# Aligned-attention block on one core: normalisations and turns placed per batch inside the neighbouring stages

## What was changed

- The context is split into three bf16 parts (a float32 matmul with the identity, then subtractions of the kept part, with ScalarE copying each part out of PSUM) before the 0/1 products; `on` is bf16, and each float32 product becomes three bf16 products into the same PSUM tile.
- Per batch, beneath the products of the next batch: VectorE takes the statistics and the first normalised rows, GpSimd works out both inverse deviations by powers, ScalarE forms the doubly normalised rows, TensorE turns them, ScalarE keeps them and SyncE spills them.
- The rotation of q and k takes four wide VectorE instructions per half step in place of ten.
- Projection, residual sum, layer norm, turning, logits, routing and scatter run per batch as extra rounds of self-attention, at fixed units after the batch's last step, with a tail of 70 units after the last step for the last batch.
- The quantisation and turning of the FFN weights move into the experts' stage, whose ring of expert weights goes from 4 to 3 and whose PSUM ring goes from 4 to 3; the cross-attention mask comes in halves.

```diff
+        high = sb("ctx_high", [P, B * KT * D], BF16)
+        small = ctxT[:, :, :, :].rearrange("p b h s -> p (b h s)").bitcast(BF16)
+        part = [high[:, :], small[:, 0:B * KT * D], small[:, B * KT * D:2 * B * KT * D]]
...
+        on = [sb(f"on{i}", [P, S], BF16) for i in range(3)]
...
+        flat, pieces = ctx.rearrange("p n d -> p (n d)"), B * KT * D // 512
+        def total(b, jt):
+            return ps[b % 2 * 2 + jt // 2][:, jt % 2 * D:(jt % 2 + 1) * D]
...
+                for b in range(B):
+                    sp.wait_ge(hkept, DH * (b + 1))
+                    sp.dma_start(hT_d[b], hT[:, b % 2, :, :]).then_inc(spilled[b % 2], 16)
...
+                for b in range(B):
+                    q, n = slice(b * QT, (b + 1) * QT), 9 * b + 1
+                    pool.wait_ge(averaged, QT * (b + 1))
+                    ts(v1[:, q], mv[:, q, 1], EPS, None, ALU.add).then_inc(mathed, 1)
+                    pool.wait_ge(mathed, n + 1)
+                    tt(r1[:, q], v1[:, q], half[:, :], ALU.pow).then_inc(mathed, 1)
+                    pool.wait_ge(mathed, n + 2)
...
-                        i = nc.vector.scalar_tensor_tensor(x_sb[:, t, :], ps[b % 2 * QT + jt][:, 0:D], gate[:, 0:1],
+                        i = nc.vector.scalar_tensor_tensor(x_sb[:, t, :], total(b, jt), gate[:, 0:1],
                                                            x_sb[:, t, :], ALU.mult, ALU.add)
                     i.then_inc(added, 1)
+                    dve.wait_ge(added, b + 1)
+                    for t in range(b * QT, (b + 1) * QT):
+                        nc.vector.bn_stats(stats[:, t, :], x_sb[:, t, :]).then_inc(stated, 1)
+                    for t in range(b * QT, (b + 1) * QT):
+                        dve.wait_ge(stated, t + 1)
+                        nc.vector.bn_aggr(mv[:, t, :], stats[:, t, :]).then_inc(averaged, 1)
+                def rows(b):
+                    dve.wait_ge(mathed, 9 * b + 3)
+                    for t in range(b * QT, (b + 1) * QT):
+                        nc.vector.tensor_scalar(y_sb[:, t, :], x_sb[:, t, :], mv[:, t, 0:1], r1[:, t:t + 1],
+                                                ALU.subtract, ALU.mult).then_inc(rowed, 1)
...
@@ -721,7 +795,10 @@
                                                    below[n % 2][:, :], ALU.is_ge, ALU.mult).then_inc(lit, 1)
                     if n >= KT and n % KT == 3:
                         add(n // KT - 1)
+                    if n >= KT and n % KT == 6:
+                        rows(n // KT - 1)
                 add(B - 1)
+                rows(B - 1)
...
+                def keep_part(n, i):
+                    if i:
+                        act.wait_ge(lessened, less_of(n, i))
+                    else:
+                        act.wait_ge(raised, n + 1)
+                    nc.scalar.copy(part[i][:, n * 512:(n + 1) * 512], ps[4 + n % 4][:, :]).then_inc(copied, 1)
+                for m in range(pieces + 2):
+                    for i in range(3):
+                        if 0 <= m - i < pieces:
+                            keep_part(m - i, i)
...
+                for b in range(B):
+                    act.wait_ge(mathed, 9 * (b + 1) + 1)
+                    if b >= 2:
+                        act.wait_ge(hturned, DH * (b - 1))
+                    for t in range(b * QT, (b + 1) * QT):
+                        nc.scalar.activation(hn[:, t % (2 * QT), :], x_sb[:, t, :], ACT.Identity, bias=off[:, t:t + 1],
+                                             scale=r12[:, t:t + 1]).then_inc(named, 1)
+                    if b >= 2:
+                        act.wait_ge(spilled[b % 2], 16)
+                    for h in range(DH):
+                        act.wait_ge(hturned, DH * b + h + 1)
+                        nc.scalar.activation(hT[:, b % 2, h, :], ps[4 + b % 2 * 2 + h][:, :], ACT.Identity,
+                                             bias=vecs[:, 1, h:h + 1], scale=vecs[:, 0, h:h + 1]).then_inc(hkept, 1)
...
+                pe.wait_ge(ctx_in, 16)
+                def raise_ctx(n):
+                    if n >= 4:
+                        pe.wait_ge(copied, copy_of(n - 4, 2))
+                    nc.tensor.matmul(ps[4 + n % 4][:, :], ident[:, :], flat[:, n * 512:(n + 1) * 512], start=True,
+                                     stop=True).then_inc(raised, 1)
+                def lessen_ctx(n, i):
+                    pe.wait_ge(copied, copy_of(n, i - 1))
+                    nc.tensor.matmul(ps[4 + n % 4][:, :], minus[:, :], part[i - 1][:, n * 512:(n + 1) * 512], start=False,
+                                     stop=True, skip_group_check=True).then_inc(lessened, 1)
+                for m in range(pieces + 2):
+                    if m < pieces:
+                        raise_ctx(m)
+                    for i in (1, 2):
+                        if 0 <= m - i < pieces:
+                            lessen_ctx(m - i, i)
                 pe.wait_ge(shaped, RB)
                 pe.wait_ge(taken, 32 * B)
                 for i in range(2):
                     nc.tensor.transpose(ps[i][:, 0:B * KT], turned[i][:, :], ident[0:B * KT, 0:B * KT]).then_inc(flipped, 1)
-                pe.wait_ge(ctx_in, 16)
+                pe.wait_ge(copied, 3 * pieces)
...
+                def turn(b):
+                    pe.wait_ge(named, QT * (b + 1))
+                    if b >= 2:
+                        pe.wait_ge(hkept, DH * (b - 1))
+                    for h in range(DH):
+                        for t in range(QT):
+                            last = nc.tensor.transpose(ps[4 + b % 2 * 2 + h][:, t * P:(t + 1) * P],
+                                                       hn[:, b % 2 * QT + t, h * P:(h + 1) * P], ident[:, :])
+                        last.then_inc(hturned, 1)
                 for n in range(B * KT):
                     b, t = n // KT, n % KT
                     pe.wait_ge(lit, n + 1)
                     if t == 0 and b >= 2:
                         pe.wait_ge(added, b - 1)
                     for jt in range(QT):
-                        last = nc.tensor.matmul(ps[b % 2 * QT + jt][:, 0:D], on[n % 3][:, jt * P:(jt + 1) * P],
-                                                ctx[:, n, :], start=(t == 0), stop=(t == KT - 1))
+                        for i in range(3):
+                            last = nc.tensor.matmul(total(b, jt), on[n % 3][:, jt * P:(jt + 1) * P],
+                                                    part[i][:, n * D:(n + 1) * D],
+                                                    start=(t == 0 and i == 0 and jt % 2 == 0),
+                                                    stop=(t == KT - 1 and i == 2), skip_group_check=True)
                     last.then_inc(summed, 1)
+                    if n >= KT and t == KT - 1:
+                        turn(b - 1)
+                turn(B - 1)
...
+                for at in tail:
+                    heads.fill(pe, at)
...
+    def behind(self, b):
+        return (b + 1) * NG * self.units + 6
+    def mask_rounds(self):
+        kinds = ((0, "oturn", 0), (1, "oturn", 1), (5, "oproj", 0), (7, "oproj", 1), (22, "hturn", 0), (24, "hturn", 1),
+                 (27, "logit", 0), (53, "cum", 0))
+        return [(self.behind(b) + r, None, (kind, b, i)) for b in range(B) for r, kind, i in kinds]
...
     def load(self, sp):
         for b in range(B):
+            if b == 1:
+                sp.wait_ge(self.zeroed, 1)
+                for q in range(NEXP * CAP // (8 * P)):
+                    sp.dma_start(self.after.xs[q * 8 * P:(q + 1) * 8 * P, :].rearrange("(p r) k -> p r k", p=P),
+                                 self.zeros[:, :, :]).then_inc(self.cleared, 16)
+                for ex in range(self.after.weights.early):
+                    self.after.weights.load(sp, ex)
...
-        for i, (part, table) in enumerate(((0, 1), (1, 0), (0, 0), (1, 1))):
-            for c in range(2):
-                j = nc.vector.tensor_tensor(self.tmp[:, i, c, :, :], src[:, :, c, part * hw:(part + 1) * hw],
-                                            self.rope[:, table, th, :], ALU.mult)
-        j.then_inc(self.rotated, 1)
+        pairs, tmp = src[:, :, 0:2, :], [self.tmp[:, i, :, :, :] for i in range(2)]
+        def both(table):
+            return ap_of(table, 0, [table.ap[0], table.ap[1], [0, 2], table.ap[2]])
+        nc.vector.tensor_tensor(tmp[0], pairs, both(self.rope[:, 1, th, :]), ALU.mult)
+        nc.vector.tensor_tensor(tmp[1][:, :, :, 0:hw], pairs[:, :, :, hw:HD], both(self.rope[:, 0, th, 0:hw]), ALU.mult)
+        nc.vector.tensor_tensor(tmp[1][:, :, :, hw:HD], pairs[:, :, :, 0:hw], both(self.rope[:, 0, th, hw:HD]),
+                                ALU.mult).then_inc(self.rotated, 1)
         eng.wait_ge(self.rotated, n)
         nc.vector.nop().then_inc(self.freed["dve"], 1)
-        nc.vector.tensor_tensor(self.qr[:, :, th, 0:hw], self.tmp[:, 0, :, :, :], self.tmp[:, 1, :, :, :], ALU.subtract)
```

(146 more changed lines are left out.)

471 lines of the change are left out of this document (246 added, 225 removed).

## What the kernel has to compute

```python
x = x + tanh(g_xattn[0]) * dtw_align(ctx_1024, layernorm(x))   # 0/1 span matrix of a DTW path, times the context
h = layernorm(x)                                               # no gain
h = h + attend(layernorm(h) * ln1_g + ln1_b) @ Wproj            # causal, 16 heads of 16, rotary q and k
f = layernorm(h) * ln2_g + ln2_b
gates = softmax(f @ Wgate); top 2 of 8 experts, capacity 512 rows each, positions by a running count
moe = sum over the two experts of gate * (gelu(f @ W1 + b1) @ W2 + b2)
x = x + tanh(g_ffn[0]) * (h + moe)
x = x + tanh(g_xattn[1]) * cross_attention(layernorm(x), ctx_1024, mask)
x = x + tanh(g_ffn[1]) * fp4_ffn(layernorm(x))                 # weights and activations quantised in blocks of 16
```

## Baseline

| | |
|---|---|
| median of three runs | 2267.08 us (2266.83 to 2270.08) |
| profiled execution | 2269.12 us, its span 2266.4 us |
| granted TensorE clock, mean of the span | 0.851 of full speed |
| TensorE busy in the span | 72% |
| VectorE busy in the span | 68% |
| ScalarE busy in the span | 41% |
| GpSimd busy in the span | 6% |

### Profiler output for the unedited kernel

The page is one execution under the profiler, slowest core; times in us unless marked ns, Lnnn a source line. Parts: engine busy times, 40 slices in busy tenths (PEclk is TensorE's granted clock), DMA queues, the critical chain, the costliest instruction groups (busy, mean ns, idle before and its releaser), DMA issues. The chain is left out here.

```text
span 2266.4 us, 36045 instructions
## 1 busy us (share of the span) xinstructions
PE 1638.9 (72%) x11506; PEld 932.5 (41%) x11568; DVE 1542.9 (68%) x6730; ACT 923.9 (41%) x1768; POOL 135.4 (6%) x164
## 2 busy tenths in 40 slices
PE   5865600197363888887329999489999999995898
PEld 3643400044352555544315667223333333323565
DVE  4699999899765888883550111487777777744897
ACT  1444431263001566664113111146666667662332
POOL 2000000000000000000150000302010000000000
PEclk8966555598686899998559999689999999997999
DMA  3211110236001000000534320904132221101000
GB/s 114 76 54 57 61 61 29 65 105 230 1 24 48 11 11 2 11 2 1 203 142 159 116 77 19 178 1 103 24 66 67 42 47 24 24 1 39 1 19 19
DMA packets 92867, 132.19 MB, mean 58 GB/s; under 512 B 11784, under 2 KB 69698, under 8 KB 91294
## 3 DMA queue, kind: packets, MB, share of 16 engines
q1 hardware_dynamic: 84468, 109.76, 17.2%
q10 hardware_dynamic: 5168, 12.85, 1.5%
q0 software_dynamic: 3072, 7.53, 1.3%
HBM read 87.57 MB, written 43.40 MB: 58 GB/s over the span
## 5 line engine op out<-in xcount | busy, mean ns | idle before, releaser
L1292 ACT ACTIVATE xam_exp<-xam_s 128x512 f32<-128x512 f32 x512 | 300.1, 598 | 183.8 <-PE xam_s L1158 135.7
L1124 PE MATMUL xam_s<-xa_kT,xa_qT 96*128 96x512 bf16 x512 | 201.7, 395 | 31.0 <-DVE xam_max L1219 25.5
L1219 DVE CUSTOM_DVE_ANT_0 xam_junk<-xam_s,xa_mask_q 128x512 bf16<-128x512 f32 x256 | 170.3, 688 | 68.1 <-PE xam_s L1124 67.9
L1219 DVE CUSTOM_DVE_ANT_0 xam_junk<-xam_s,xf_mask_q 128x512 bf16<-128x512 f32 x256 | 169.1, 688 | 60.4 <-PE xam_s L1124 59.2
L1155 PE MATMUL xam_s<-xa_qT,xa_kT 99*128 99x512 bf16 x512 | 196.3, 383 | 10.5 <-ACT xam_exp L1292 10.3
L1158 PE MATMUL xam_s<-xa_mask_k,identb 128*128 128x512 bf16 x454 | 172.7, 380 | 0.0
L450 DVE TENSOR_TENSOR_SCAN cost<-m,cost,dist_chunk 128x33 f32<-128x33 f32 x576 | 164.3, 285 | 0.2 <-issue 0.2
L368 PE MATMUL ps_d<-xnT,ctxT 128*32 128x112 f32 (+4 forms) x3168 | 101.2, 298 | 75.9 <-ACT stage L518 37.2
L1219 DVE CUSTOM_DVE_ANT_0 l0m_junk<-l0m_s,l_tri_q 128x128 bf16<-128x128 f32 (+3 forms) x256 | 118.8, 488 | 42.7 <-PE l0m_s L1124 40.0
L817 PE MATMUL ps_e<-near,start_terms 128*128 128x512 f16 x66 | 19.5, 295 | 161.0 <-DMA lag<-c_lag 161.0
L368 PEld LDWEIGHTS ps_d<-xnT,ctxT 128*32 128x32 f32 x3168 | 90.1, 158 | 109.3 <-ACT x_sb L518 48.0
(11 more groups left out here) (328 smaller groups left out, 3334.3 us busy)
## 6 DMA issues: line engine op xcount, KB each, us to landing
exw_w<-L_ffn_W SPq DMA_DIRECT2D x16, 1024.0 KB, 7.8
xa_kT<-keys_d SPq DMA_DIRECT2D x96, 128.0 KB, 4.6
dist_chunk<-dist SPq DMA_DIRECT2D x36, 264.0 KB
values_d<-kv_values SPq DMA_DIRECT2D x16, 512.0 KB, 2.7
xf_mask<-mask_BxSxS_ik SPq DMA_DIRECT2D x4, 2048.0 KB, 9.3
xa_vt<-values_d SPq DMA_DIRECT2D x16, 512.0 KB, 6.7
keys_d<-kv_keys SPq DMA_DIRECT2D x16, 384.0 KB, 2.5
x_sb<-x SPq DMA_DIRECT2D x2, 2048.0 KB, 11.4
```

Source lines behind the costliest of these rows:

```text
L1124: nc.tensor.matmul(ps1[n % 2][:, 0:w], qT[0:STK, slot(g, h), qt * P:(qt + 1) * P], kT[0:STK, slot(g, h), f * 512:f * 512 + w], start=True, ...
L1219: nc.vector.tensor_tensor_reduce(junk[:, n % NJ, 0:w], ps1[n % 2][:, 0:w], heads.bias_q(g, qt, f), 1.0, NEG * 4, ALU.add, ALU.max, mx[:, g ...
L1292: nc.scalar.activation(ebuf[at % NE][:, q0:512], ps2[at % 2][:, q0:512], ACT.Exp).then_inc(exped, 1)
```

## Measured

Faster: a run takes 2.7% less time than it did.

The kernel now takes 2205.54 us in the median (2205.06 to 2213.27), against 2267.86 us for the kernel before in the same session: a ratio of 0.973 (95% interval 0.971 to 0.976), 62.3 us less. The profiled span is 2204.1 us where it was 2266.4, so the two spans can be set against each other stage by stage.

A forecast was written before the change was run, and what follows sets the result against it. Two seams, stages waiting behind barriers with TensorE mostly idle, were taken to bound the kernel where the change acts. 23 + 85 - 15 - 10 = 83 us saved, so about 2184 us, range 2148 to 2214.

The forecast's parts named there:

- the first seam: Between the 0/1 products and self-attention: 27 of 50 us stay (loads, barriers, last batch's norms and turns), a saving of 23.
- the second seam: Between self-attention and the experts, 137 us: only the last batch's chain, barrier and load remain, about 52 us, saving 85.
- 15 in self-attention: Self-attention, 330 us before, was expected to take 15 us longer with three batches of routing and projection beneath it.
- 10 in the experts: Experts' stage: turning the FFN weights beneath it, where TensorE is busy 214 of 219 us, costs 10 us.
- 34 us on VectorE and 25 on TensorE: Self-attention: work that three batches of routing and projection add to these two engines.
- the wide rotation: Self-attention: said to take some 13 us off, set against the work added by routing and projection.
- The products: 0/1 products, 46 us: counted as 0 gain, since VectorE, busy 41 us and given more work, sets the pace.
- splitting the context: Ahead of the 0/1 products: doing this first was said to delay their start by some 5 us.
- The other side: Self-attention's units stop over 1 us at each of some 110 inserted steps, eating all gain: near 2285 us; no chance given.

## Looking back

### Why the forecast was right in kind and its gain 21 us too large

The forecast was 2184 us; 2205.5 were measured. It counted 83 us of gain (the first seam 23, the second 85, less 15 in self-attention and 10 in the experts); 62.3 came.

**Main cause of the gain.** Three of four batches run their chain from the projection to the scatter beneath self-attention, and the second seam falls from 137.6 to 55.3 us, 82.3 less (forecast 85). This overlap was undone alone: with the rounds of all batches behind self-attention the kernel takes 2261.3 us (a single execution), 55.8 more than with the rounds beneath it and only some 7 less than the kernel before. Behind, the three batches add 87 us to the stretch (142.2 for 55.3), beneath they add 39 to self-attention (362.0 for 323.1). The first seam gives 18.6 us more (forecast 23), and in the trace the norms, turns and spills of three batches stand beneath the products; no run undid that part alone.

**The term that was mis-sized: self-attention, +29.7 us where 15 were forecast.** The forecast put 34 us on VectorE and 25 on TensorE for three batches of rounds, credited the wide rotation with 13, and expected 15. It did not say how 34 and 25 become the 28 us that its sum leaves for the rounds. Apart, the two parts are: the rounds +39 us (13 a batch), the rotation -9 (332.3 to 323.1 with the rounds behind; put back to narrow with the rounds beneath, it costs 8.7). So the credit was some 4 us too large and the rounds were 11 us dearer.

**Which engine's work was paid.** VectorE's small steps were cheap: 39 more copies in each of three batches lengthened the stage by 2.7 us, for 12.8 us more of VectorE's busy time. TensorE's work was not. Without the projection of the first three batches the stage is 8.7 us shorter, for 14.1 us less of TensorE's busy time, while VectorE's stays. Over the steps that hold the rounds, the stage is 35.7 us longer than without them, with TensorE busy 32.1 us longer and VectorE 26.4. The windows of the kernel before warned of it: TensorE was busy 273 of the 330 us, and VectorE's 257 only seemed as tight, since VectorE spent 40 us of the rest waiting for scores, which TensorE makes. After the change that wait is longer still (kernel before, kernel after; the last columns are the idle time and what ended it):

```profile
L1219 DVE CUSTOM_DVE_ANT_0 l0m_junk<-l0m_s,l_tri_q 128x128 bf16<-128x128 f32 (+3 forms) x256 | 118.8, 488 | 42.7 <-PE l0m_s L1124 40.0
```

```profile
L1371 DVE CUSTOM_DVE_ANT_0 l0m_junk<-l0m_s,l_tri_q 128x128 bf16<-128x128 f32 (+3 forms) x256 | 121.8, 486 | 60.1 <-PE l0m_s L1274 58.0 <-issue 0.2
```

TensorE is not the only pace, though: it waits for VectorE's maxima of the scores for 28.0 us of the stage, against 19.7 with the rounds behind. And VectorE's work is not cheap in every place. The rotation stands before q and k of the next units, and 12 us more of busy time there cost 8.7. And one row that VectorE writes a unit ahead of TensorE's turn leaves TensorE standing. The first batch's second turns, kernel after, timeline of both engines:

```profile
846.02 0.22 PE L1274 MATMUL l0m_s<-l_kT,l_qT 96*128 96x128 bf16 x1
...
847.68 0.42 DVE L1642 TENSOR_TENSOR l_qr<-l_ropetmp 128x256 f32<-128x256 f32 x1
848.14 0.42 DVE L1711 TENSOR_SCALAR l_hn<-y_sb,l_mv,l_rstd 128x256 f32<-128x256 f32 x1
...
848.71 0.66 PE L1663 MATMUL l0m_prep<-ident,l_hn 128*128 128x128 f32 x2 [2.46 <-DVE l_hn L1711]
```

Four rotation instructions stand ahead of the row, TensorE waits 2.46 us, and VectorE in turn waits for scores that queue behind the turns. Moving turns, logits and routing four units later moved the excess along and left the stage at 362.1 us. A larger distance between row and turn was not tried.

**The clock, by estimate, adds to the rounds.** Behind that wait of TensorE the granted clock falls. Windows of the kernel after about that wait; the column behind the busy times is the granted clock:

```profile
844.00:846.00 2.00, 2.00 (x20) 1.53 (x19) 1.51 (x5) 0.54 (x2) 0.00 (x0) 1.00 0.00 0
846.00:848.20 2.20, 0.24 (x4) 0.07 (x2) 1.91 (x7) 1.43 (x4) 0.00 (x0) 0.99 0.00 0
848.20:854.70 6.50, 5.99 (x35) 3.66 (x36) 3.06 (x12) 3.39 (x8) 0.65 (x1) 0.50 0.00 1
854.70:858.00 3.30, 3.30 (x38) 2.82 (x37) 2.97 (x11) 1.98 (x5) 0.66 (x1) 0.96 0.00 0
```

TensorE is busy without a gap, idle for 2.46 us, and then works for some 6 us at 1.2 GHz before it is back at 2.4. Over the steps that hold the rounds the mean clock is 0.94, without the rounds 0.99: 27 us of 239 at half clock, in six stretches, against 3 of 203, in one. The matmuls that both kernels share add up, line by line, to 268.3 us of busy time with the rounds and 258.3 without. So by estimate up to 10 of TensorE's 32 us are the slower clock and the rest, some 22, the rounds' own matmuls, for which the forecast had 25. No run held the clock apart. In the build with float32 products, whose self-attention is the same, TensorE spent 53 us of that stage at half clock in place of 62, and the stage took 360.9 us in place of 362.0; so the clock's share may be smaller. The Trainium skill (TensorE: Matmul & The Clock Gate, section "A second HAM failure mode: psum-queue depth-cycling") says that short, frequent idling of TensorE between groups of matmuls can make its clock swing between the two levels; the trace agrees in kind, with six stretches at half clock where the rounds stand between the units and one where they do not, and the longest wait shown above, 2.46 us, ahead of one of them.

**What the forecast did not have: +5.6 us at the experts' end.** The stores of the turned FFN weights, now issued as the experts end, must land before the barrier: 11.0 us in place of 5.4 between the last sum and cross-attention's first load. The experts' stage itself, which now holds the weights' quantisation and turns and has the shorter rings, is 11.4 us longer (forecast 10), with TensorE busy 7.1 us more; no run took these apart.

**The products: 0 was right, its reason was not.** The forecast let VectorE set the pace and charged 5 us for splitting the context. The split ended at 590.8 us, TensorE then waited 7.1 us for the path's spans, and the first product came no later. Nor does VectorE alone set the pace: it is busy 47.4 of the 58.5 us and TensorE 48.7, and they wait for each other, 8.3 and 7.5 us. With float32 products put back the stage takes 64.4 us in place of 58.6 and the kernel 2211.8: the turns cost about what the bf16 parts save, so that the 0 came from two terms that cancel. One float32 product took 0.448 us at full clock (32 records, two to a product, in 7.17 us), three bf16 ones 0.33. The Trainium skill (FP8 and Floating Point Precision, section "TensorE Precision Notes") says that true float32 takes four passes through the array; 0.448 against 0.11 us for one bf16 matmul agrees.

**The other side did not come.** Units that stop over 1 us at each of some 110 inserted steps would have cost the whole gain; measured were 39 us, about a third of a us a step. Some luck is in the measured time: 7.8 us of the gain lie before the first product and in cross-attention and FFN, where the other builds of the new kernel take 3 to 8 us more than this one, about as much as the kernel before.

### What to carry to other kernels

Work moved beneath a stage is paid mostly by what it adds to the engine that the others wait for: read that engine's busy time with and without the rounds, and price the other engines' small steps near zero only where they fill gaps and nothing next in line needs them. Place a step that another engine needs well ahead of that engine's turn, since here TensorE ran at half clock behind such a wait. A store moved to the end of a stage is paid at the barrier.

### What the runs showed of the hardware that was not expected

The powers that give the inverse deviations on GpSimd are slow for their size. One took 0.57 to 0.59 us on 128x1 and over 1 us on 128x4 (kernel after, groups of the products and the first seam):

```profile
L705 POOL TENSOR_TENSOR ln_r<-ln_v,ln_half 128x4 f32<-128x4 f32 x4 | 5.6, 1396 | 0.3
L713 POOL TENSOR_TENSOR ln_r<-ln_v,ln_half 128x4 f32<-128x4 f32 x4 | 4.8, 1196 | 0.3
```

Of the first group the three beneath the products took about 1.5 us each, the fourth, with VectorE idle, 1.04.

The products begin at half clock. TensorE had waited 7.1 us just before; while it split the context, from 575 to 588 us, it was busy 12.95 of 13 us at a clock of 1.00. In the first 6 us of the products TensorE is busy all the time and the clock is 0.52, then 1.00:

```profile
600.00:606.00 6.00, 6.00 (x30) 4.16 (x30) 3.63 (x8) 0.00 (x0) 0.00 (x0) 0.52 0.01 3
606.00:658.50 52.50, 42.73 (x378) 36.38 (x377) 43.81 (x107) 9.12 (x16) 16.13 (x27) 1.00 0.05 21
```

A bf16 matmul of 256 columns came every 0.21 us in the first of the two windows and every 0.11 us in the second.
